# States and adjacency laid out by partition, side masks in two steps, attention with a list for each bank and a last graph in halves

## The chip, the cores and the metric

The kernel runs on the 8 cores of one Trainium2 chip. Each core takes 8 of the 64 graphs and never talks to another. The metric is the device time of the slowest core in microseconds (us). The profile shows one execution: TensorE (PE, its weight loads PEld), VectorE (DVE), ScalarE (ACT), GpSimd (POOL) and SyncE (SP), which issues all DMA.

## The reference

There are 64 graphs of 128 nodes and 384 features, with an adjacency of zeros and ones. Six layers of four kinds follow each other (the second and third kind have two layers each); before each kind the states are normalised and cut at zero, and its result is added to them:

```python
h = jnp.maximum(_layernorm(x), 0.0)
x = x + _L0_gnn_ref(h, adj, ...)      # one directed layer
h = jnp.maximum(_layernorm(x), 0.0)
x = x + _L1_gnn_ref(h, adj, ...)      # two directed layers
h = jnp.maximum(_layernorm(x), 0.0)
x = x + _L2_gnn_ref(h, adj, ...)      # two bilinear layers
h = jnp.maximum(_layernorm(x), 0.0)
x = x + _L3_gnn_ref(h, adj, ...)      # one attention layer, 12 heads of 32
```

- Directed: `u = h @ h.T / sqrt(d)`, softmax, times the adjacency, renormalised by row; the parts above the diagonal, on it and below it meet three projections of h; then a norm with gamma and beta, and relu.
- Bilinear: `u = h W_left h.T` on and above the diagonal, `h W_right h.T` below it, exp, times the adjacency, renormalised by row, times a projection; a norm, and relu.
- Attention: q, k, v of 12 heads; scores plus beta times the adjacency where it is above 0, -9e15 elsewhere; softmax; times v.

## The kernel before

All products with weights are in parts: weights and states are each split into a rounded high part and a low part, and `product` (L116 to L118) runs three matmuls for each (high x high, high x low, low x high). The eight graphs of a core are two halves of four (GROUP). A step t is one layer on one half; there are 12 (STEPS): t = 0 to 5 directed ("D"), 6 to 9 bilinear ("B"), 10 and 11 the attention ("A"). Each engine's program is written out by hand, in order, and waits on semaphores; an engine that waits holds everything behind it. There is no planner.

**Start.** SP loads the states of graphs 0, 1, 2 (`load_first_states`, L306), the first weight matrix in three thirds (L312), the states of graph 3, then biases and the other two matrices, the states of the second half (L318) and the adjacency (L319); its transposed form comes later (L327). In DRAM states and adjacencies are stored graph by graph, so a DMA row is 1536 B of states or 512 B of adjacency. VectorE takes the statistics (L886) and norms (L896) of the first graphs; TensorE transposes them (L355), ScalarE takes the high part (L690), VectorE the low part (L913). For the weights ScalarE rounds each third (L848), GpSimd (L1425) takes the low part of the first third and VectorE (L902) of the other two, after which TensorE starts the first projection.

**Directed steps.** TensorE: projections, scores (L393), cross terms (L403), transposes of the masked scores (L410), convolutions (L419, L420). VectorE: projections out of PSUM (L933), row maxima (L940, L944), masking (L951), transposed masks (L972), the scales (L957 to L966), splitting of later weights (L1002), and `take_d_context`, which is `take_convolution` (L980) followed by `d_norm_stats` (L986 to L991). GpSimd: the power of the variance, scale and shift (L1327 to L1336), gamma and beta (L1341, L1343), for opening layers the pre-norm's power (L1311), and at the end of step 3 `make_side_masks` (L1319, L1321): the adjacency above the diagonal and its transposed form, for all eight graphs, which the bilinear steps multiply with. ScalarE: exponents, pre-norms (L685), norms (L710), high parts.

**From D to B.** In step 5 TensorE transposes graphs 2 and 3 of step 6, runs the last two convolutions and goes on to six mixes (`mix`), each into one of two banks; ScalarE copies a mix out (L748), VectorE subtracts it for the low part (L1099), and mix n waits for mix n - 2 to be emptied. ScalarE's norms of graphs 0 and 1 (L710) stand ahead of the first copy, those of graphs 2 and 3 behind the second and third.

**Into the attention.** VectorE adds the residuals of step 9 (L921), takes the pre-norm's statistics (L876 to L882) and shifts (L908) of the second half; ScalarE norms its four graphs (L685) and then copies values, transposed states and scores.

**Attention.** It runs in 16 units, two for each graph (SETS = 2): six probabilities are transposed (L618) and, woven between them, the outputs of the unit two earlier are made (L633, two rows for each). `OUTPUTS_IN` maps unit v + 2 to these. Head scores of the next graph (L606) come ahead of each even unit. Two banks, the ring, are shared by the attention's fills: T (transposed states), M0 to M5 (queries and keys of the second half), V (values), and O (the outputs of a graph). `RING` lists all of them in order; an entry's bank is its place modulo 2, and `ring_free` (L573) makes it wait until the entry two places ahead has left its bank. Outputs leave when VectorE has run `finish`: a reciprocal (L1244) and a product (L1246). In the list the outputs of graph 6 stand two places behind those of graph 5, and those of graph 7 two places behind those of graph 6. GpSimd adds the result to the states (L1405), for the last graph VectorE does (L1253), and SP stores it (L343).

## Time and profile before

| | us |
|---|---|
| median of 3 runs (lowest, highest) | 385.21 (384.56, 386.75) |
| the profiled execution | 384.98 |
| its span on core 0, the slowest | 383.2 |
| spans of cores 1 to 7 | 379.4, 381.4, 377.6, 377.2, 379.8, 379.3, 378.0 |
| granted clock, core 0 / core 4 | 0.982 / 0.996 |
| busy: PE, PEld, DVE, ACT, POOL | 366.9, 325.4, 295.8, 163.8, 119.6 |

How to read it: the span runs from the first to the last instruction. A timeline row has the start, the duration, engine and line, the operation with output <- inputs, and the count; a bracket at its end says how long the engine stood idle before it and what ended that. Matmuls are pipelined: each is shown longer than the distance to the next. "PEclk" is the granted clock as a share of 2.4 GHz; 0.5 is 1.2 GHz.

### The profile page before, as it was taken

The numbers are of one execution on the slowest core, as the hardware profiler recorded it, in microseconds if no ns is written. First come the engines' busy times: TensorE is split into PE (matmuls) and PEld (weight loads), VectorE is DVE, ScalarE is ACT, GpSimd is POOL, SyncE is SP. The second block draws the span as 40 slices with busy tenths as digits, with TensorE's granted clock in tenths as the row PEclk, the third lists the DMA queues.
The fourth block names the chain that finished last, engine by engine and source line by source line (L and its number), as shares of the span: only waits on it lengthen the run. The fifth ranks groups of instructions, "written<-read, shape, count | busy, mean of one in ns | idle before, by whom it ended". The sixth has DMA issues, their size and how long they took to land.

```text
span 383.2 us, 6513 instructions; the slowest of 8 cores (377.2 to 383.2 us)
## 1 busy us (share of the span) xinstructions
PE 366.9 (96%) x2240; PEld 325.4 (85%) x2240; DVE 295.8 (77%) x971; ACT 163.8 (43%) x365; POOL 119.6 (31%) x203
## 2 busy tenths in 40 slices
PE   6899999999999999999999999999999989999984
PEld 5898898898898998996896897897896868889984
DVE  4789899999689698999686997995997845467612
ACT  3343342352340341244365215345226477688720
POOL 3201861852922953925801000000011370112111
PEclk9999999999999999999999999999999999999966
DMA  7998722002004002200010042000000000000101
GB/s 155 250 263 280 187 90 64 0 2 62 1 2 123 2 1 63 62 2 2 7 56 0 1 115 73 2 0 2 0 1 2 0 2 1 22 23 26 40 21 41
DMA packets 9616, 19.55 MB, mean 51 GB/s; under 512 B 1648, under 2 KB 6640, under 8 KB 9456
## 3 DMA queue, kind: packets, MB, share of 16 engines
q1 hardware_dynamic: 9584, 19.14, 17.8%
q8 instruction: 18, 0.29, 0.3%
q14 instruction: 14, 0.11, 0.1%
HBM read 17.57 MB, written 1.57 MB: 50 GB/s over the span
## 4 chain that ended last, share of the span: by engine, by line
PE 78%; DVE 12%; ACT 4%; issue 3%; DMA 2%; POOL 1%; SPq 1%; DVEq 0%
PE bank L116 19%; PE bank L118 18%; PE bank L117 18%; PE bank L633 5%; PE bank L618 4%; PE bank L420 3%; PE bank L419 3%; PE bank L355 2%; DMA raw_weights<-in_weights 2%; PE bank L393 2%; DVE hT L913 2%; PE bank L606 1%; DVE proj L933 1%; PE bank L541 1%; DVE features L921 1%
## 5 line engine op out<-in xcount | busy, mean ns | idle before, releaser
L116 PE MATMUL bank<-weights_high,hT 128*128 128x384 f32 x288 | 101.6, 353 | 3.5 <-ACT head_value L794 1.8
L118 PE MATMUL bank<-weights_high,hT 128*128 128x384 f32 x288 | 97.3, 338 | 0.0
L117 PE MATMUL bank<-weights_low,hT 128*128 128x384 f32 x288 | 97.0, 337 | 0.0
L116 PEld LDWEIGHTS bank<-weights_high,hT 128*128 128x128 f32 x288 | 54.6, 190 | 5.7 <-ACT head_value L794 2.6
L117 PEld LDWEIGHTS bank<-weights_low,hT 128*128 128x128 f32 x288 | 54.6, 190 | 0.9
L118 PEld LDWEIGHTS bank<-weights_high,hT 128*128 128x128 f32 x288 | 54.5, 189 | 0.0
L933 DVE TENSOR_TENSOR proj<-bank,directed_bias 128x384 f32<-128x384 f32 x72 | 38.9, 550 | 9.6 <-PE bank L118 9.3
L116 PE MATMUL bank<-hT,weights_high 128*128 128x512 f32 x108 | 43.3, 401 | 1.3 <-DVE hT L913 0.9
L118 PE MATMUL bank<-hT,weights_low 128*128 128x512 f32 x108 | 42.2, 390 | 0.0
L117 PE MATMUL bank<-hT,weights_high 128*128 128x512 f32 x108 | 42.1, 390 | 0.0
L710 ACT ACTIVATE h<-h,shift,rstd 128x384 f32<-128x384 f32 x24 | 17.0, 706 | 46.6 <-POOL shift L1336 46.6
L913 DVE SCALAR_TENSOR_TENSOR hT<-bank,hT 128x384 fp32r<-128x384 f32 x48 | 24.8, 551 | 13.0 <-ACT hT L690 13.0
L633 PEld LDWEIGHTS bank<-head_value,probsT 128*128 128x128 f32 x192 | 30.4, 226 | 1.9 <-issue 1.4
L633 PE MATMUL bank<-head_value,probsT 128*128 128x33 f32 x192 | 30.0, 258 | 1.3 <-issue 1.3
L690 ACT ACTIVATE hT<-bank 128x384 fp32r<-128x384 f32 x48 | 21.4, 489 | 21.9 <-PE bank L355 21.9
L1376 POOL TENSOR_TENSOR std<-var,half_const 128x2 f32<-128x2 f32 x8 | 6.1, 766 | 77.1 <-DVE var L1148 77.1
L826 ACT ACTIVATE scores<-scores,minus_max 128x128 f32<-128x128 f32 x96 | 29.9, 392 | 0.0
L618 PE MATMUL bank<-ident,scores 128*128 128x128 f32 x96 | 26.9, 311 | 2.5 <-issue 2.5
L1311 POOL TENSOR_TENSOR pre_rstd<-pre_var,minus_half 128x2 f32<-128x2 f32 x14 | 9.8, 702 | 61.2 <-DVE pre_var L882 61.2
L748 ACT ACTIVATE mixed<-bank 128x512 fp32r<-128x512 f32 x24 | 14.4, 598 | 33.9 <-PE bank L118 33.9
L1327 POOL TENSOR_TENSOR inv<-var,minus_half 128x1 f32<-128x1 f32 x24 | 13.5, 563 | 48.5 <-DVE var L991 48.5
L1343 POOL TENSOR_TENSOR h<-h,directed_beta 128x384 f32<-128x384 f32 x24 | 27.8, 1159 | 1.9
(125 smaller groups left out, 750.5 us busy)
## 6 DMA issues: line engine op xcount, KB each, us to landing
raw_weights<-in_weights SPq DMA_DIRECT2D x17, 576.0 KB, 5.3
out<-features SPq DMA_DIRECT2D x8, 192.0 KB, 1.9
directed_bias<-in_directed_bias SPq DMA_DIRECT2D x1, 1152.0 KB, 18.2
features<-in_x SPq DMA_DIRECT2D x4, 192.0 KB, 4.1
features<-in_x SPq DMA_DIRECT2D x1, 768.0 KB, 13.0
raw_weights<-in_weights SPq DMA_DIRECT2D x3, 192.0 KB, 5.7
directed_bias<-in_directed_bias SPq DMA_DIRECT2D x3, 192.0 KB, 11.3
directed_gamma<-in_directed_gamma SPq DMA_DIRECT2D x1, 576.0 KB, 9.9
```

The source lines that it names most:

```text
L116: pe.matmul(out, left[0], right[0], start=start, stop=False)
L117: pe.matmul(out, left[0], right[1], start=False, stop=False)
L118: return pe.matmul(out, left[1], right[0], start=False, stop=stop)
L618: last = pe.transpose(probsT_bank[bank][:, c * NODES:(c + 1) * NODES], scores[:, g % 2, c * ROW_TILES + tiles[bank], :], ident[:, :])
L633: last = pe.matmul(ring_of(n, f"O{g}")[:, k * WIDE:(k + 1) * WIDE], probsT[:, g % 2, k % ROW_TILES, k // ROW_TILES, :], head_value[:, n, g ...
L690: act.activation(hT[:, t % HALVES, :, 0, g, :], hT_bank_of(t, g)[:, 0:FEATS].rearrange("p (c n) -> p c n", c=CHUNKS), ACT.Relu).then_inc(h ...
L710: act.activation(h[:, t % HALVES, g, :], h[:, t % HALVES, g, :], ACT.Identity, bias=shift[:, g:g + 1], scale=rstd[:, g:g + 1]).then_inc(d_ ...
L748: act.activation(mixed[:, 0, out_chunk, :, side, :], mix_bank[n % 2][:, :].rearrange("p (g n) -> p g n", g=GROUP), ACT.Copy)\
L826: last = act.activation(scores[:, g % 2, k, :], scores[:, g % 2, k, :], ACT.Exp, bias=minus_max[:, g % 2, k // ROW_TILES, j:j + 1], scale= ...
L913: dve.scalar_tensor_tensor(hT[:, t % HALVES, :, 1, g, :], hT_bank_of(t, g)[:, 0:FEATS].rearrange("p (c n) -> p c n", c=CHUNKS), 0.0, hT[:, ...
L933: dve.tensor_tensor(proj[:, g, m, :], w_bank[n % MATS][:, 0:FEATS], d_bias[:, t // HALVES, m, :], ALU.add)\
L1343: pool.tensor_tensor(at, at, d_beta[:, t // HALVES, :], ALU.add)\
```

## The change

- On the host, states and adjacencies of a core are stored node by node (`transpose(1, 0, 2)`), so that a partition's share is one contiguous row: 3072 B for two graphs' states, 6144 B for the second half, 4096 B for an adjacency. The first states come in three loads (graph 0; 1 and 2; 3).
- The first weight matrix is one load; ScalarE rounds its first two thirds, then takes the transposed states of graph 0, then the last third. VectorE takes both low thirds ahead of graph 1's low part.
- The two side masks are made in step 2 and step 4, each once the transposed scores of that step are done.
- In step 5 VectorE empties both first convolutions and the transposed states ahead of the norm's statistics; ScalarE's norms of graphs 2 and 3 move back one mix.
- Ahead of the attention, statistics of the first pair come between the residuals, and ScalarE norms that pair ahead of its last qk copy.
- The ring becomes two lists, one for each bank, written out; the fills M4 and V0 to V3 move forward.
- In unit 15 the transposes come ahead of the outputs instead of between them. The last graph's outputs are made in two banks and finished in two halves.

```diff
+FIRST_LOADS = [(0, 1), (1, 3), (3, 4)]
+SIDE_MASKS = (2, 4)
-FILLS_AHEAD = {SETS * k: [(1, f"M{2 * k}")] for k in range(1, MIXES // 2)}
-FILLS_AFTER = {0: [(1, "M0")], 1: [(1, "M1")]} | {SETS * k: [(1, f"M{2 * k + 1}")] for k in range(1, MIXES // 2)}
-FILLS_AFTER |= {MIXES + 2 * (g + 1): [(1, f"V{g}")] for g in range(GROUP)}
+FILLS_AHEAD = {2: [(1, "M2")]}
+FILLS_AFTER = {0: [(1, "M0")], 1: [(1, "M1")], 2: [(1, "M3")], 3: [(1, "M4")], 4: [(1, "M5")],
+               6: [(1, "V0")], 8: [(1, "V1")], 10: [(1, "V2")], 13: [(1, "V3")]}
-RING = FIRST_FILLS + FILLS_BEFORE
...
+RINGS = [(FIRST_FILLS + FILLS_BEFORE)[bank::2] for bank in range(2)]
+RINGS[0] += [(1, "M0"), (1, "M2"), (1, "M3"), (1, "M4"), (0, "O1"), (1, "V0"), (0, "O3"), (1, "V2"), (1, "O1"), (1, "O3")]
+RINGS[1] += [(1, "M1"), (0, "O0"), (1, "M5"), (0, "O2"), (1, "V1"), (1, "O0"), (1, "V3"), (1, "O2")]
+LAST_GRAPH = (HALVES - 1, GROUP - 1)
...
+        def outputs_bank(n, g, s):
+            return head_bank[0] if (n, g) == LAST_GRAPH and s else ring_of(n, f"O{g}")
...
-            for g in range(GROUP - 1):
-                load_first_states(g)
-            for c in range(CHUNKS):
-                sp.dma_start(raw[:, first_chunk(c)], weights[:, first_chunk(c)]).then_inc(first_raw_in[c], 16)
-            load_first_states(GROUP - 1)
+            load_first_states(0)
+            load_first_states(1)
+            sp.dma_start(raw[:, 0:LAYER // MATS], weights[:, 0:LAYER // MATS]).then_inc(raw_in[0], 16)
+            load_first_states(2)
...
-                if place(n, what) >= 2:
-                    pe.wait_ge(*leaves(*RING[place(n, what) - 2]))
+                ring = RINGS[bank_nth(n, what)]
+                place = ring.index((n, what))
+                if place:
+                    pe.wait_ge(*leaves(*ring[place - 1]))
...
+                    beside = heads and v < UNITS - 1
+                    if beside:
                         begin_outputs(*heads)
                     for i in range(of_unit):
                         transpose_prob(v, i)
-                        if heads:
+                        if beside:
+                            output(*heads, i)
+                    if heads and not beside:
+                        begin_outputs(*heads)
+                        for i in range(of_unit):
                             output(*heads, i)
...
-                        if n in (1, 2):
-                            d_norm(t, n + 1)
+                        if n in (2, 3):
+                            d_norm(t, n)
...
             take_first_high(0)
+            take_first_high(1)
             take_hT_high(0, 0)
-            take_first_high(1)
+            take_first_high(2)
             take_hT_high(0, 1)
-            take_first_high(2)
...
                 else:
+                    take_convolution(t, 0)
+                    take_convolution(t, 1)
                     take_hT_low(t + 1, 2)
                     take_hT_low(t + 1, 3)
-                    take_d_context(t, 2)
-                    take_d_context(t, 3)
+                    take_convolution(t, 2)
+                    d_norm_stats(t, 0)
+                    take_convolution(t, 3)
+                    d_norm_stats(t, 1)
                     for n in range(MIXES):
                         take_mix_low(t + 1, n)
+                        if n in (0, 1):
+                            d_norm_stats(t, n + 2)
...
+            def finish_last():
+                n, g = LAST_GRAPH
+                for part in range(SETS):
...
+                    dve.reciprocal(sums, wide[:, :, :, HEAD]).then_inc(inv_sum_done, 1)
...
+                    dve.tensor_tensor(normed, wide[:, :, :, 0:HEAD], sums.unsqueeze(3).to_broadcast([P, ROWS, TILES, HEAD]), ALU.mult)\
+                       .then_inc(head_out_ready, 1)
...
+                    dve.tensor_tensor(at, normed, at, ALU.add).then_inc(last_y_ready, 1)
...
-                for g in range(GROUP):
-                    residual(FIRST_A - 1, g)
-                for pair in range(PAIRS):
-                    pre_norm_stats(FIRST_A + 1, pair)
-                for pair in range(PAIRS):
-                    pre_shift_of(FIRST_A + 1, pair)
+                residual(FIRST_A - 1, 0)
+                residual(FIRST_A - 1, 1)
+                pre_norm_stats(FIRST_A + 1, 0)
+                residual(FIRST_A - 1, 2)
+                residual(FIRST_A - 1, 3)
+                pre_shift_of(FIRST_A + 1, 0)
+                pre_norm_stats(FIRST_A + 1, 1)
+                pre_shift_of(FIRST_A + 1, 1)
...
+                if t in SIDE_MASKS:
+                    pool.wait_ge(d_dT_in_psum, t + 1)
+                    make_side_mask(SIDE_MASKS.index(t))
                 rstd_and_shift_of(t, 0)
...
-                if t == 3:
-                    make_side_masks()
```

## Rows read from the trace of the kernel before

**Rows 1.** The page's first part: busy us (share of the span) xinstructions

```profile
PE 366.9 (96%) x2240; PEld 325.4 (85%) x2240; DVE 295.8 (77%) x971; ACT 163.8 (43%) x365; POOL 119.6 (31%) x203
```

**Rows 2.** The view of the cores: span and mean granted clock

```profile
core 0: 383.2 us, clock 0.982
...
core 4: 377.2 us, clock 0.996
```

**Rows 3.** Timeline of core 0, start (start us, us, what)

```profile
12.33 0.49 PE L355 MATMUL bank<-ident,h 128*128 128x128 f32 x3
```

**Rows 4.** The same instruction on core 4

```profile
11.04 0.49 PE L355 MATMUL bank<-ident,h 128*128 128x128 f32 x3
```

**Rows 5.** Windows of core 0: length, busy of five engines, PEclk, DMA share, GB/s

```profile
365.00:370.00 5.00, 4.53 (x23) 4.56 (x24) 0.92 (x2) 0.94 (x3) 1.00 (x1) 0.59 0.11 39
...
375.00:380.00 5.00, 4.34 (x24) 4.24 (x24) 0.48 (x3) 0.00 (x0) 0.99 (x1) 0.62 0.11 39
```

**Rows 6.** Timeline of core 0's TensorE, attention

```profile
319.38 0.82 PE L618 MATMUL bank<-ident,scores 128*128 128x128 f32 x6
...
341.36 0.30 PE L618 MATMUL bank<-ident,scores 128*128 128x128 f32 x1 [0.41 <-issue]
...
345.10 0.95 PE L606 MATMUL bank<-qkT 32*128 32x128 f32 x24
...
365.47 0.30 PE L618 MATMUL bank<-ident,scores 128*128 128x128 f32 x1 [1.29 <-issue]
...
375.11 4.34 PE L633 MATMUL bank<-head_value,probsT 128*128 128x33 f32 x24 [1.28 <-issue]
```

**Rows 7.** Timeline of core 4's TensorE, the last outputs

```profile
370.55 2.84 PE L633 MATMUL bank<-head_value,probsT 128*128 128x33 f32 x24 [1.28 <-issue]
```

**Rows 8.** Timeline of core 0's ScalarE, a value's copy

```profile
362.54 0.49 ACT L794 ACTIVATE head_value<-bank 128x384 f32<-128x384 f32 x1 [0.41 <-PE bank L118]
```

**Rows 9.** Timeline of core 0's VectorE, the last graph

```profile
379.75 0.56 DVE L1246 TENSOR_TENSOR h<-bank,inv_sum 128x384 f32<-128x384 f32 x1
```

**Rows 10.** Timeline of core 0 around the second side mask

```profile
133.20 2.40 POOL L1321 TENSOR_TENSOR side_mask<-minus_edge_bias,upper_t 128x1024 f32<-128x1024 f32 x1
...
134.47 1.15 DVE L944 TENSOR_SCALAR row_max<-row_max 128x4 f32<-128x4 f32 x1
...
139.04 0.33 PE L410 MATMUL bank<-ident,e 128*128 128x128 f32 x1 [0.64 <-DVE delta_sum L951]
```

**Rows 11.** Timeline of core 0, end of step 2

```profile
87.55 0.69 POOL L1311 TENSOR_TENSOR pre_rstd<-pre_var,minus_half 128x2 f32<-128x2 f32 x1 [5.87 <-DVE pre_var L882]
...
88.84 1.35 DVE L1002 TENSOR_TENSOR weights_low<-raw_weights,weights_high 128x1152 fp32r<-128x1152 f32 x1
...
94.30 0.33 PE L116 MATMUL bank<-weights_high,hT 128*128 128x384 f32 x1
```

**Rows 12.** Timeline of core 0, from step 5 into step 6

```profile
177.82 1.01 DVE L913 SCALAR_TENSOR_TENSOR hT<-bank,hT 128x384 fp32r<-128x384 f32 x2
...
178.88 0.50 PE L116 MATMUL bank<-hT,weights_high 128*128 128x512 f32 x1 [0.48 <-DVE hT L913]
...
179.25 0.71 ACT L710 ACTIVATE h<-h,shift,rstd 128x384 f32<-128x384 f32 x1 [0.99 <-POOL shift L1336]
...
182.13 0.68 DVE L1099 TENSOR_TENSOR mixed<-bank,mixed 128x512 fp32r<-128x512 f32 x1
```

**Rows 13.** Timeline of core 0, into the attention

```profile
307.03 1.30 ACT L685 ACTIVATE h<-features,pre_shift,pre_rstd 128x384 f32<-128x384 f32 x2 [0.38 <-DVE pre_shift L908]
...
308.76 0.44 PE L116 MATMUL bank<-weights_high,hT 128*128 128x384 f32 x1 [1.34 <-ACT head_value L794]
```

**Rows 14.** The chain that ended last, start (start us, us, what)

```profile
3.13 7.38 DMA raw_weights<-in_weights
```

**Rows 15.** Timeline of core 0, SP's first three issues

```profile
0.81 1.33 SPq L307 DMA_DIRECT2D features<-in_x  x3
```

**Rows 16.** The page's DMA issues: count, KB each, median us from issue to landing

```profile
raw_weights<-in_weights SPq DMA_DIRECT2D x17, 576.0 KB, 5.3
```

More of the change, by code:

```diff
@@ L191, in build @@
             minus_max, inv_sum = sb("minus_max", [P, 2, ROWS, ROW_TILES], stack=one_kind), sb("inv_sum", [P, 2, HEADS], stack=one_kind)
-        x_in = [sem(f"x_in_{g}") for g in range(GROUP)]
+        x_in = [sem(f"x_in_{nth_load}") for nth_load in range(len(FIRST_LOADS))]
         x_later_in, adj_in, adjT_in, first_params_in, params_in = (
@@ L199, in build @@
         raw_in = [sem(f"raw_in_{m}") for m in range(MATS)]
-        first_raw_in = [sem(f"first_raw_in_{c}") for c in range(CHUNKS)]
         first_high_done, first_low_done = sem("first_high_done"), [sem(f"first_low_done_{c}") for c in range(CHUNKS - 1)]
@@ L272, in unit, with bank_nth @@
             return v // SETS // GROUP, v // SETS % GROUP, range(s * TILES, (s + 1) * TILES)
-        def place(n, what):
-            return RING.index((n, what))
+        def bank_nth(n, what):
+            return 0 if (n, what) in RINGS[0] else 1
         def ring_of(n, what):
-            return ring_bank[place(n, what) % 2]
+            return ring_bank[bank_nth(n, what)]
+        def outputs_bank(n, g, s):
+            return head_bank[0] if (n, g) == LAST_GRAPH and s else ring_of(n, f"O{g}")
         def hT_bank_of(t, g):
@@ L629, in begin_outputs @@
                 pe.wait_ge(pT_ready_dve, (n * GROUP + g) * SETS + s + 1)
+                if (n, g) == LAST_GRAPH and s:
+                    pe.wait_ge(heads_ready, GRAPHS * ROW_TILES)
             def output(n, g, s, i):
                 k = i // TILES * ROW_TILES + s * TILES + i % TILES
-                last = pe.matmul(ring_of(n, f"O{g}")[:, k * WIDE:(k + 1) * WIDE], probsT[:, g % 2, k % ROW_TILES, k // ROW_TILES, :],
+                last = pe.matmul(outputs_bank(n, g, s)[:, k * WIDE:(k + 1) * WIDE], probsT[:, g % 2, k % ROW_TILES, k // ROW_TILES, :],
                                  head_value[:, n, g, k, :], start=True, stop=True)
-                if s == SETS - 1 and i == ROWS * TILES - 1:
-                    last.then_inc(out_in_psum, 1)
+                if i == ROWS * TILES - 1:
+                    if s == SETS - 1:
+                        last.then_inc(out_in_psum, 1)
+                    elif (n, g) == LAST_GRAPH:
+                        last.then_inc(last_first_half_in_psum, 1)
             def attention():
@@ L884, in first_stats @@
             def first_stats(g):
-                dve.wait_ge(x_in[g], 16)
+                dve.wait_ge(x_in[[first <= g < end for first, end in FIRST_LOADS].index(True)], 16)
                 dve.bn_stats(pre_stats[:, g, :], features[:, g, :]).then_inc(pre_stats_done, 1)
@@ L1311, in pre_rstd_of, with make_side_mask @@
                 pool.tensor_tensor(pre_rstd[:, two], pre_var[:, two], minus_half[:, two], ALU.pow).then_inc(pre_rstd_done, 1)
-            def make_side_masks():
-                def every(mask):
-                    return mask[:, :].unsqueeze(1).to_broadcast([P, GRAPHS, NODES])
-                pool.wait_ge(adj_in, 16)
-                pool.tensor_tensor(side_mask[:, :, 0, :], adj_t[:, :, :], every(upper), ALU.mult).then_inc(side_mask_ready, 1)
-                pool.wait_ge(adjT_in, 16)
-                pool.tensor_tensor(side_mask[:, :, 1, :], adjT_t[:, :, :], every(upper_t), ALU.mult).then_inc(side_mask_ready, 1)
+            def make_side_mask(side):
+                of_side, loaded, mask = ((adj_t, adj_in, upper), (adjT_t, adjT_in, upper_t))[side]
+                pool.wait_ge(loaded, 16)
+                pool.tensor_tensor(side_mask[:, :, side, :], of_side[:, :, :], mask[:, :].unsqueeze(1).to_broadcast([P, GRAPHS, NODES]),
+                                   ALU.mult).then_inc(side_mask_ready, 1)
             def d_rstd_of(t, g):
@@ L1473, in lay_out @@
     return [{name: np.ascontiguousarray(part) for name, part in
-             (shared | {name: whole[core * GRAPHS:(core + 1) * GRAPHS] for name, whole in split.items()}).items()}
+             (shared | {name: whole[core * GRAPHS:(core + 1) * GRAPHS].transpose(1, 0, 2) for name, whole in split.items()}).items()}
             for core in range(CORES)]
```

60 lines of the change are left out of this document (33 added, 27 removed).

## The prediction

> **What bounds the kernel now.** The first row of the page says that TensorE is busy 96% of the span, with no other engine near it [rows 1]. So an edit pays only where TensorE itself stands still, or where its clock is low. I therefore read next which core is last and with what clock, then TensorE's own timeline for every bracket "idle before".
>
> Core 0 ends at 383.2 us with clock 0.982, core 4, which runs the same program, at 377.2 with 0.996 [rows 2]. The kernel's time is that of the last core, so these 6.0 us matter. 1.3 us of them arise at the start: the transposes of the third graph begin at 12.33 on core 0 [rows 3] and at 11.04 on core 4 [rows 4]. The other 4.7 are at the end, where core 0 is granted 0.59 of the clock in 365 to 370 and 0.62 in 375 to 380, mixtures of the two levels, 2.4 and 1.2 GHz [rows 5]. The fall comes right after TensorE stood still for 1.29 us, and the second one around a wait of 1.28 [rows 6]. The same 24 output matmuls take 4.34 us on core 0 [rows 6] and 2.84 on core 4 [rows 7].
>
> **Two-bank ring, attention (units are half graphs, 16 in all).** The order before is one list over two banks, so a fill waits for whatever stood two places ahead. The waits that come of it are four of about 0.4 (at 332.20, 341.36, 352.49 and 358.98; the second stands in the rows), 1.29 at 365.47 and 1.28 at 375.11 [rows 6]; all wait for VectorE to have divided the outputs of the graph before. With a list for each bank and the value fills moved up:
> - The fill M4 follows M3, which ScalarE emptied long ago, and the outputs of graphs 2, 4 and 5 follow M5, V1 and V2, which are older by a whole unit: -0.4 x 4 = -1.6.
> - Outputs of graph 6 (at 365.47) now follow V3, filled directly before. ScalarE's copy of a value takes 0.49 [rows 8], and with 0.1 each side of it TensorE waits about 0.7 instead of 1.29: -0.6.
> - Outputs of graph 7 follow those of graph 5, long divided, so 1.28 goes whole. The price: in the last unit with transposes these are no longer woven between outputs. Six transposes alone take 0.6 to 0.8 [rows 6], 12 output matmuls 2.84 / 2 = 1.42 [rows 7], together 2.0 to 2.2, where a woven unit takes (345.10 - 341.36) / 2 = 1.87 [rows 6]: +0.3. In return the last probabilities are copied while older outputs run.
> - The last graph in halves: after TensorE's last matmul come a reciprocal, a product of 0.56 [rows 9] and an addition of the same size over 384 columns; only 192 remain. I take 0.2 off each of the two wide ones: -0.4. Bounds: nothing (fixed cost of the instructions) and 0.6.
>
> Sum: -1.6 - 0.6 - 1.28 + 0.3 - 0.4 = -3.6 us, if ScalarE and VectorE keep up. That they can is seen at 341.36 to 345.10, where two units run with no fill between them or behind them, and TensorE goes on to the next head scores without a gap [rows 6]; in the new order every pair but the last has a fill in it.
>
> **Clock.** Of the waits ahead of the low stretches 0.7 and nearly nothing are left, so I expect the clock to stay at 2.4 GHz until the last outputs. These are now some 36 output matmuls with nothing between them, 4.3 us, the thinnest work there is; the clock may fall in them. I charge core 0 one microsecond in place of 4.7: -3.7. The ends are 0 and -4.7.
>
> **Side masks.** GpSimd makes both back to back; the second takes 2.40 us from 133.20, and VectorE's scaling of 4 columns, begun at 134.47, takes 1.15 and ends with it; the masked scores come late and TensorE waits 0.64 at 139.04 [rows 10]. After the change the first mask runs in step 2, behind the second pre-norm scale on GpSimd, which ends at 88.24 [rows 11], the second in step 4 behind the transposed scores, when VectorE's next operations read PSUM. The wait goes: -0.7, the two other delayed transposes beside it counted. Behind the first mask on GpSimd stands the scale of step 2's first graph, which needs VectorE's statistics from after the split; the mask is done by 90.7. On VectorE the split of weights at 88.84 may stand behind it, at most until 90.7, 1.8 us. What TensorE misses first is the bank that VectorE empties after the split and the scales. The split ends at 90.2, the refill begins near 94.3 [rows 11]; of these 4.1 us the scales and the emptying take about 1.9 by my estimate, so 2.2 of cover hide the 1.8: price 0, and 1.8 if the cover is gone. The Trainium skill ("SBUF — State Buffer", Who interferes with whom) has it that a VectorE instruction with two SBUF inputs and a GpSimd instruction that reads SBUF exclude each other for the whole instruction; by that rule the split really loses the 1.8 us and the change's placing in step 2 is the worse one, but the sum stays, since the cover is longer.
>
> **Last directed step into the first bilinear one.** TensorE waits for VectorE's low part of the transposed states at 178.88, 0.48 idle, and the transposed product ahead of it is drawn out as well [rows 12]. The change puts two norm statistics (about 1.05 each) behind these, so this wait goes: -0.9. But the statistics feed GpSimd's shift, and ScalarE has the norm of graph 1 in its queue before the first copy of a mix. That norm starts at 179.25 today [rows 12]; about 2.1 later it ends at 182.05, the copy and the 0.68 subtraction bring 183.4, where today the subtraction ends at 182.81 [rows 12]. The third mix waits for that bank. So the wait moves two mixes on and grows: net +0.4. Bounds -0.9 and +0.8.
>
> **Into the attention.** TensorE waits 1.34 at 308.76 for ScalarE's copy of a value, which stands behind the norms of graphs 2 and 3 begun at 307.03, these behind VectorE's second shift [rows 13]. The change brings the norms of graphs 0 and 1 forward, but the second shift still comes after four residuals and both statistics: the same work, the same time. 0, with +0.2 if the reordered pair makes the last qk copy late, -0.5 if GpSimd is quicker.
>
> **Start.** Weights of the first matrix came in thirds, the last one issued at 3.13 and landed 7.38 later, at 10.51 [rows 14]; the transposes followed at 12.33 [rows 3]. Now it is one load in the third slot, at 0.81 + 2 x 0.45 = 1.7 [rows 15]. A load of this size takes 5.3 in the median when the queue is empty [rows 16]: 7.0 is the lower end. It stands behind 576 KB of states, so I take 8.3; the upper end is 9.5. But nothing of it can be used before all has landed: three ScalarE copies (1.35), five VectorE operations (two lows of the states take 1.01 [rows 12], so 2.5) and the wait for the norm make 4.1, against 1.8 behind the last third before. 8.3 + 4.1 = 12.4 and for a core with a late load 12.8, against 12.33: +0.5. Ends -1.2 and +1.5. The other loads in wider rows (adjacencies, second half of the states) have nobody waiting: 0.
>
> **Sum** against the profiled execution: 383.2 - 3.6 - 3.7 - 0.7 + 0.4 + 0 + 0.5 = 376.1 us span. That execution took 384.98, 1.8 more than its span, and is 0.2 below the median. So 377.9, and with the median 378.1; I say 378.0.
>
> **Rivals.**
> - The clock's cost stays (0.20). For: the thin last outputs are one unbroken run now, and a wait is left at graph 6. Against: on core 4 the same waits cost nothing. 378.0 + 3.7 = 381.7.
> - Everything lands well (0.15): load at 7.0 (-1.7) and the wait of the third mix does not come (-1.0): 375.3.
> - ScalarE becomes the bound in the attention (0.08): the small waits (1.6) come back as waits for exponents. For: TensorE's units get denser by all that is saved, and ScalarE's work stays. Against: the pair without a fill [rows 6]. 378.0 + 1.6 = 379.6.
> - Slower (0.04): the one wide load lands as late as the last third did, at 10.5. Then TensorE has nothing from its warm-up to 13, the start costs 2.2 instead of 0.5, and if the clock falls to 1.2 GHz there for some 14 us of span, 7 more; with the end's clock cost unchanged, 378.0 + 1.7 + 7 + 3.7 = 390.4. It decides from 9.1 us of loss against the forecast. Against: the clock stays at full through today's gaps at the start.
>
> **How the numbers follow.** The forecast has 0.53, the rivals 0.20, 0.15, 0.08 and 0.04. 0.5%, 1.9 us, is about what a measurement of this kernel tells from no change. The range takes in the first three rivals with part of their spread: 374.6 to 382.4. Within 0.5% (383.3 to 387.1) lies the first rival together with a late load and a dear third mix: 0.06. Slower: 0.04. Faster: 0.90.
>
> **What would show it.** TensorE's timeline: no wait ahead of units 4, 6, 10, 12; one of about 0.7 ahead of unit 14, none ahead of the last outputs; core 0's clock at 1.00 to 370. Masks of 2.4 us in steps 2 and 4 and no wait at the fourth transposed score. A wait before the third mix near 182. Transposes of the third graph at 12 to 13. Wrong if the clock still falls after unit 14, or if a fill waits in a new place.

## The result, and the profile after

The changed kernel takes 380.29 us in the median of 4 runs (379.82 to 380.38) beside 385.04 for the kernel before (384.56 to 386.75): a ratio of 0.9866, 95% interval 0.9835 to 0.9898. 4.8 us are gone, where 7.0 were predicted. (Of runs e9 and e12 below one disturbed run each is left out of the median.) The profiled execution took 380.38, 1.8 more than its span. The page's first part, then the view of the cores (span, granted clock), which answers to [rows 2]:

```profile
PE 364.2 (96%) x2240; PEld 323.4 (85%) x2240; DVE 295.2 (78%) x974; ACT 163.5 (43%) x365; POOL 120.0 (32%) x203
```

```profile
core 0: 376.8 us, clock 0.992
...
core 4: 378.6 us, clock 0.988
```

Core 0 fell by 6.4 us; core 4, which had been the quickest at 377.2, rose to 378.6 and now sets the time. To see where, I took from TensorE's timeline of all eight cores the first instruction of a few places that both kernels have, and the distance from one to the next (us):

| from the place ahead to ... | before, core 0 | before, median | after, core 0 | after, median | after, core 4 |
|---|---|---|---|---|---|
| cross terms of step 0 | 22.51 | 21.57 | 24.37 | 24.81 | 24.85 |
| cross terms of step 4 | 110.27 | 110.39 | 110.27 | 110.27 | 110.27 |
| cross terms of step 5 (masks) | 28.47 | 28.45 | 27.57 | 27.57 | 27.57 |
| transposed delta, step 6 (D to B) | 40.67 | 40.67 | 41.62 | 41.62 | 41.61 |
| transposed delta, step 9 | 84.56 | 84.41 | 84.37 | 84.53 | 84.59 |
| first head scores | 19.52 | 19.52 | 19.56 | 19.56 | 19.56 |
| second head scores (entry) | 9.71 | 9.73 | 9.96 | 9.94 | 11.14 |
| end (attention) | 67.54 | 64.78 | 59.07 | 59.08 | 59.04 |

Three places gave time back, all of them ahead of the attention.

**Start.** The chain that ended last has the load; then ScalarE's, then TensorE's timeline on core 0, then windows (length, busy of five engines, PEclk, DMA share, GB/s), to set beside [rows 14] and [rows 3]:

```profile
1.70 7.31 DMA raw_weights<-in_weights
```

```profile
9.03 0.94 ACT L868 ACTIVATE weights_high<-raw_weights 128x384 fp32r<-128x384 f32 x2 [6.95 <-DMA raw_weights<-in_weights]
```

```profile
10.99 0.44 PE L118 MATMUL bank<-weights_high,hT 128*128 128x384 f32 x1 [3.04 <-DVE hT L933]
...
13.19 0.84 PE L361 MATMUL bank<-ident,h 128*128 128x128 f32 x3
```

```profile
11.00:14.00 3.00, 3.00 (x13) 2.55 (x14) 2.77 (x9) 0.14 (x1) 0.79 (x1) 0.75 0.97 303
14.00:17.00 3.00, 3.00 (x15) 2.96 (x14) 1.49 (x3) 0.60 (x2) 1.35 (x5) 0.68 1.01 289
```

The load landed at 9.0, TensorE stood still for 3.04 us, and 1.5 us after it had begun again its clock fell to 1.2 GHz: the windows at 0.75 and 0.68 are mixtures of the two levels, and the transposes of the third graph take 0.84 where they took 0.49. Seven of the eight cores show such a fall. On core 3 no fall is recorded, and it is late all the same:

```profile
14.30 0.84 PE L361 MATMUL bank<-ident,h 128*128 128x128 f32 x3
```

The same 0.84 as on core 0, with a granted clock of 1.00 from 11 to 17 us: at the start a core can work at the pace of 1.2 GHz without the granted clock showing it.

**From D to B.** TensorE, then ScalarE, core 0:

```profile
182.62 0.39 PE L119 MATMUL bank<-hT,weights_high 128*128 128x512 f32 x1
182.84 0.39 PE L120 MATMUL bank<-hT,weights_low 128*128 128x512 f32 x1
184.88 0.50 PE L118 MATMUL bank<-hT,weights_high 128*128 128x512 f32 x1 [1.65 <-DVE mixed L1125]
```

```profile
182.92 0.71 ACT L728 ACTIVATE h<-h,shift,rstd 128x384 f32<-128x384 f32 x1 [1.34 <-POOL shift L1377]
183.53 1.06 ACT L766 ACTIVATE mixed<-bank 128x512 fp32r<-128x512 f32 x2
```

The wait at 178.88 [rows 12] is gone, and the one ahead of the third mix is 1.65. Between the two starts lie 2.04 us where the two ahead lie 0.22 apart, so 1.8 are lost: the bracket is the smaller number, since the matmul ahead of a wait is shown longer than its distance to the next.

**Entry into the attention.** TensorE and ScalarE on core 0, and a window of core 4:

```profile
310.76 0.44 PE L118 MATMUL bank<-weights_high,hT 128*128 128x384 f32 x1 [1.58 <-ACT head_value L814]
```

```profile
309.03 1.31 ACT L703 ACTIVATE h<-features,pre_shift,pre_rstd 128x384 f32<-128x384 f32 x2 [1.32 <-DVE pre_shift L928]
```

```profile
310.00:315.00 5.00, 3.56 (x12) 3.20 (x12) 2.77 (x23) 3.10 (x8) 5.00 (x6) 0.67 0.00 0
```

The wait of [rows 13] is 1.58 for 1.34, and on core 4 alone the clock fell behind it: 1.2 us.

**Attention.** TensorE on core 0, then its windows, to set beside [rows 6] and [rows 5]; then VectorE's last two operations:

```profile
366.55 0.30 PE L626 MATMUL bank<-ident,scores 128*128 128x128 f32 x1 [0.63 <-ACT head_value L814]
...
368.27 1.22 PE L626 MATMUL bank<-ident,scores 128*128 128x128 f32 x6
...
369.32 4.11 PE L643 MATMUL bank<-head_value,probsT 128*128 128x33 f32 x36
```

```profile
365.00:370.00 5.00, 4.23 (x37) 3.70 (x36) 1.51 (x3) 2.43 (x7) 0.99 (x1) 1.00 0.11 39
370.00:375.00 5.00, 3.43 (x31) 3.31 (x30) 2.69 (x9) 0.00 (x0) 0.99 (x1) 0.93 0.11 39
```

```profile
373.70 0.36 DVE L1292 TENSOR_TENSOR h<-bank,inv_sum 128x192 f32<-128x192 f32 x1
...
374.17 0.36 DVE L1296 TENSOR_TENSOR features<-h,features 128x192 f32<-128x192 f32 x1
```

The four waits of 0.4 are gone, 0.63 is left ahead of unit 14, none ahead of the last outputs, and the clock is 1.00 where it was 0.59. All eight cores now need 59.0 to 59.6 for this stretch, where they needed 62.9 to 67.5. The rest is not free of the clock, though. The 36 last outputs take 4.11 on core 0 at full clock and 4.55 on core 3, whose clock falls inside them. In the nine profiled executions of this study whose attention is this one, the stretch is above 59.2 on 27 of 72 cores and above 60.0 on 6. The worst is core 0 of run e6 below, which was the slowest core of that execution; TensorE, then its window:

```profile
368.17 5.67 PE L643 MATMUL bank<-head_value,probsT 128*128 128x33 f32 x36
```

```profile
370.00:375.00 5.00, 3.84 (x21) 3.70 (x20) 2.28 (x7) 0.00 (x0) 0.99 (x1) 0.54 0.11 39
```

**Masks.** GpSimd, VectorE, and TensorE's transposes of step 4, core 0:

```profile
90.06 2.36 POOL L1361 TENSOR_TENSOR side_mask<-adj_t,upper 128x1024 f32<-128x1024 f32 x1
```

```profile
90.63 1.82 DVE L928 SCALAR_TENSOR_TENSOR pre_shift<-pre_mv,pre_rstd 128x2 f32<-128x2 f32 x1
...
92.36 1.34 DVE L1022 TENSOR_TENSOR weights_low<-raw_weights,weights_high 128x1152 fp32r<-128x1152 f32 x1
```

```profile
139.77 0.60 PE L416 MATMUL bank<-ident,e 128*128 128x128 f32 x4
```

The wait at the fourth transposed score [rows 10] is gone. The first mask holds VectorE: a shift of two columns, 0.15 elsewhere, takes 1.82 and ends with it. TensorE doesn't notice: 110.27 us to step 4 as before.

### The profile page after: what moved, and what is told of

It is laid out like the page before. It is cut to its first block, busy times and chain, and to the rows that moved or that the text cites. A ratio compares the mean times of both kernels' runs of the same rounds, so it can differ in the third digit from the quotient of the medians.

```text
span 378.6 us, 6516 instructions; the slowest of 8 cores (376.8 to 378.6 us)
## 1 busy us (share of the span) xinstructions
PE 364.2 (96%) x2240; PEld 323.4 (85%) x2240; DVE 295.2 (78%) x974; ACT 163.5 (43%) x365; POOL 120.0 (32%) x203
## 4 chain that ended last, share of the span: by engine, by line
PE 83%; DVE 6%; ACT 5%; DMA 2%; issue 1%; POOL 1%; SPq 0%; DVEq 0%
PE bank L118 20%; PE bank L120 19%; PE bank L119 19%; PE bank L426 4%; PE bank L425 4%; PE bank L643 4%; PE bank L626 3%; PE bank L361 3%; PE bank L399 2%; DMA raw_weights<-in_weights 2%; PE bank L614 2%; DVE h L1195 1%; PE bank L547 1%; ACT h L703 1%; DVE hT L933 1%
## 5 line engine op out<-in xcount | busy, mean ns | idle before, releaser
L118 PEld LDWEIGHTS bank<-hT,weights_high 128*128 128x128 f32 x108 | 20.3, 188 | 9.1 <-DVE hT L933 2.8
L703 ACT ACTIVATE h<-features,pre_shift,pre_rstd 128x384 f32<-128x384 f32 x28 | 18.3, 703 | 21.1 <-DVE pre_shift L928 20.9
L643 PEld LDWEIGHTS bank<-head_value,probsT 128*128 128x128 f32 x192 | 26.9, 205 | 0.4
```

The costliest lines, as they stand in the source:

```text
L118: pe.matmul(out, left[0], right[0], start=start, stop=False)
L643: last = pe.matmul(outputs_bank(n, g, s)[:, k * WIDE:(k + 1) * WIDE], probsT[:, g % 2, k % ROW_TILES, k // ROW_TILES, :], head_value[:, n, ...
L703: act.activation(h[:, t % HALVES, g, :], features[:, graph(t, g), :], ACT.Identity, bias=pre_shift[:, g:g + 1], scale=pre_rstd[:, g:g + 1] ...
```

## Experiments

All verdicts by the same places of TensorE's timeline; "median" is that of the eight cores. Times are medians of 4 runs unless said (6: of 10, 11: of 3); ratios are to the kernel before on the same chip. "Run 4" is the experiment with that number here, "run e7" the one with that label.

**1. The start undone (e1_start_thirds)**

```diff
-            sp.dma_start(raw[:, 0:LAYER // MATS], weights[:, 0:LAYER // MATS]).then_inc(raw_in[0], 16)
-            load_first_states(2)
+            load_first_states(2)
+            for c in range(CHUNKS):
+                sp.dma_start(raw[:, first_chunk(c)], weights[:, first_chunk(c)]).then_inc(first_raw_in[c], 16)
+            load_first_states(3)
```

> The changed kernel with its start put back as it was: the first weight matrix in thirds, the first states graph by graph, ScalarE's and VectorE's old order there; the layout by partition stays. Theory: the late start of the changed kernel (TensorE stands still 3.04 us until 10.99, and the clock then falls to 1.2 GHz for some 3 us) comes from the one weight load, of which nothing can be used before all is there. Then the cross terms of step 0 begin near 21.6 on the median core as they did before the change (24.8 in the changed kernel), no clock of 1.2 GHz before 20 us, and the time is 380.3 - 2.7 = 377.6. Rival: the wider rows, not the load's size, make the loads land late: cross terms at 23.5 or later, 379.5 or more.

Measured: 378.42, ratio 0.9821 (0.9786 to 0.9855). Cross terms at 21.70 in the median, on no core later than 22.24, no 1.2 GHz before 300 us. ScalarE's first rounding, then TensorE, on core 0:

```profile
7.83 0.52 ACT L871 ACTIVATE weights_high<-raw_weights 128x384 fp32r<-128x384 f32 x1 [5.74 <-DMA raw_weights<-in_weights]
```

```profile
9.57 0.41 PE L118 MATMUL bank<-weights_high,hT 128*128 128x384 f32 x1 [1.46 <-POOL weights_low L1470]
...
11.69 0.49 PE L364 MATMUL bank<-ident,h 128*128 128x128 f32 x3
```

So the layout by partition is not the cause: with it and the old start the cross terms come as in the kernel before (21.57). The edit puts back the cut of the loads and, with it, the width of their rows (one graph, a third of the matrix) and the engines' old order. The order by itself is worth little (run 11); the width was not tried alone. What the rows show speaks for the size: ScalarE starts on the first third at 7.83 and on the last at 9.67, and on the one load at 9.03, so the one load is no slower as a whole, but its first third is of no use 1.2 us longer. The price in time is 1.9 us, less than the 3.1 between the two medians of cross terms. Part of those 3.1 is luck: the profiled execution (377.26) was the quickest of the four, the others took 378.3 to 378.7, and in run e7, whose start is that of the kernel before to the letter, five of eight cores show a 1.2 GHz stretch near 10 to 15 us and their cross terms at 23.2 to 23.8. Over all profiled executions of this study, cross terms later than 23.0 stand on 7 of 32 cores with thirds and on 68 of 72 with the one load (run e2 left out).

**2. The start's wait filled (e2_start_filled)**

```diff
-                keep_clock(1)
+                keep_clock(1 + 12)
```

> The changed kernel with 12 more matmuls of the kind that warms TensorE up (0.24 us each, results used by nobody) between the second states' transposes and the first product: 2.9 us of work inside a wait of 3.04. Theory: the 1.2 GHz stretch at the start follows from that idle stretch. Then the first product still begins at 11.0 on core 0, the clock is 1.00 throughout the first 20 us, the cross terms come 1.2 earlier than in the changed kernel (median core 23.6 for 24.8), the time is 379.1. Rival: the clock falls whatever goes ahead of the first dense products: cross terms at 24.8, 380.3, or a little later from the added work.

Measured: 380.40, ratio 0.9879 (0.9847 to 0.9912): no gain in time, though the median of the cross terms fell to 23.66 as the theory said, and no core shows a fall at the start. Core 0's timeline, then core 1's with a window:

```profile
7.73 0.55 PE L361 MATMUL bank<-ident,h 128*128 128x128 f32 x3 [0.44 <-DVE h L916]
8.11 3.07 PE L430 MATMUL bank<-ident 128*128 128x128 f32 x26
11.39 0.45 PE L118 MATMUL bank<-weights_high,hT 128*128 128x384 f32 x1 [0.21 <-DVE hT L933]
```

```profile
8.45 0.85 PE L361 MATMUL bank<-ident,h 128*128 128x128 f32 x3
9.09 4.45 PE L430 MATMUL bank<-ident 128*128 128x128 f32 x26
13.29 0.42 PE L118 MATMUL bank<-weights_high,hT 128*128 128x384 f32 x1
```

```profile
9.00:12.00 3.00, 3.00 (x16) 3.00 (x15) 1.26 (x5) 2.10 (x5) 1.38 (x2) 1.00 1.00 293
```

On cores 1 and 2 three transposes ahead of the filling take 0.85, as they do at 1.2 GHz (0.84 above), and not the 0.55 of core 0: TensorE had not yet come up to its full pace, though the granted clock reads 1.00. The filling then takes 4.45 us for 3.07 and itself makes the first product late. The cross terms of these two cores stand at 25.07 and 24.73, and one of them sets the time. On the other six the filled wait is followed by no fall, as the theory has it; as a remedy the filling is worth nothing.

**3. The first mix ahead of the norm (e3_first_mix_first)**

```diff
                     d_norm(t, 0)
+                    take_mix_high(t + 1, 0)
                     d_norm(t, 1)
-                    for n in range(MIXES):
+                    for n in range(1, MIXES):
```

> The changed kernel with one edit: in step 5 ScalarE copies the first mix of step 6 ahead of the norm of graph 1, not behind it. Theory: the wait of 1.65 us ahead of the third mix is that norm's place in ScalarE's queue (it starts at 182.92, the copy only at 183.53, though the mix is done at about 181). Then this wait goes to 0.2 or less, the stretch from the cross terms of step 5 to the transposed delta of step 6 shrinks from 41.6 to 40.0, and the time is 380.3 - 1.6 = 378.7. Rival: the wait only moves to the fourth mix, whose bank is copied behind the same norm, and what the norm feeds comes late: 41 or more, 380.0.

Measured: 379.33, ratio 0.9847 (0.9808 to 0.9885); the stretch is 41.20, only 0.4 less. The wait ahead of the third mix is gone, and another has come. TensorE, then ScalarE, core 0:

```profile
190.53 0.50 PE L118 MATMUL bank<-hT,weights_high 128*128 128x512 f32 x1 [1.20 <-DVE mixed L1126]
```

```profile
188.56 0.71 ACT L728 ACTIVATE h<-h,shift,rstd 128x384 f32<-128x384 f32 x1 [2.67 <-POOL shift L1378]
189.17 0.58 ACT L767 ACTIVATE mixed<-bank 128x512 fp32r<-128x512 f32 x1
```

Neither side had the place right: it is the sixth mix, whose bank the fourth copy empties; that copy stands behind the norm of graph 2, which waits 2.67 for GpSimd.

**4. The same, with the later norms moved back too (e5_mix_order_2)**

```diff
+                    take_mix_high(t + 1, 0)
                     d_norm(t, 1)
-                    for n in range(MIXES):
+                    for n in range(1, MIXES):
                         take_mix_high(t + 1, n)
-                        if n in (2, 3):
-                            d_norm(t, n)
+                        if n in (3, 4):
+                            d_norm(t, n - 1)
```

> The changed kernel with ScalarE's order in step 5 edited twice: the first mix is copied ahead of the norm of graph 1 (as in the run e3_first_mix_first), and the norms of graphs 2 and 3 stand behind the fourth and fifth copy instead of the third and fourth. In e3 the norm of graph 2 could start only at 188.56 (GpSimd's shift ended 188.5), the fourth copy stood behind it and TensorE waited 1.20 ahead of the sixth mix. Theory: that place is all that held back the rest; the stretch from the cross terms of step 5 to the transposed delta of step 6 falls from 41.6 (41.2 in e3) to 40.0, time 378.8. Rival: the later norms of graphs 2 and 3 make the residuals or GpSimd late, and TensorE waits in another place: 41 or more.

Measured: 378.45, ratio 0.9815 (0.9772 to 0.9858); the stretch is 39.68, 1.9 less than in the changed kernel and 1.0 less than before the change. No wait is left among the six mixes. So together with this order of ScalarE, VectorE's new order is good by 1.0; with ScalarE's norms where the change has them it is a loss of 0.95. (The kernel before with ScalarE's order alone was not run, so the 1.0 is not split between the two.)

**5. ScalarE's order at the entry (e6_entry_order)**

```diff
-                pre_norm(FIRST_A + 1, (2, 3))
                 for g in range(GROUP):
                     take(*FILLS_BEFORE[2 * g])
                     take(*FILLS_BEFORE[2 * g + 1])
-                    head_exponent(g // TILES, (g % TILES,))
+                    if g:
+                        head_exponent((g - 1) // TILES, ((g - 1) % TILES,))
+                    else:
+                        pre_norm(FIRST_A + 1, (2, 3))
+                head_exponent((GROUP - 1) // TILES, ((GROUP - 1) % TILES,))
```

> The changed kernel with ScalarE's order at the entry into the attention edited: the first value and the first transposed states of the second half are copied ahead of the norms of graphs 2 and 3 and not behind them, and each of the four groups of exponents stands one graph later. Theory: TensorE's wait of 1.58 at 310.76 is that place in ScalarE's queue; the first value is in its bank at about 307.7. Then the stretch from the first to the second head scores falls from 9.95 to 8.3 or less, time 380.3 - 1.7 = 378.6, and no core shows 1.2 GHz near 310, as one of eight does in the changed kernel. Rival: the norms, 0.6 later, or the exponents hold up the copies behind them, and the stretch only falls to 9.4.

Measured: 378.96, ratio 0.9818 (0.9770 to 0.9867); the stretch is 8.11 on every core. ScalarE, core 0:

```profile
308.53 0.49 ACT L814 ACTIVATE head_value<-bank 128x384 f32<-128x384 f32 x1
```

The value's copy no longer stands behind the norms (it started at 310.24, now at 308.53), and no core loses its clock there. Where the wait of 1.58 stands (ten profiled executions), the stretch is above 11 on 15 of 80 cores; with the wait of 1.34 (before, e7) or with none (e6, e9) on none of 32. That a wait of 1.34 is harmless is not shown by this: it stands on 16 cores alone. The time fell by 1.3 and not by 1.7; in the profiled execution core 0, the slowest, lost 1.6 to a fall of the clock inside the last outputs (the row of 5.67 above).

**6. One list again (e4_one_list)**

```diff
+RINGS = [RING[bank::2] for bank in range(2)]
-                    beside = heads and v < UNITS - 1
+                    beside = heads
```

(with `RING`, `FILLS_AHEAD` and `FILLS_AFTER` of the kernel before)

> The changed kernel with the ring as before: one list over two banks, the old fill times, unit 15's outputs woven between its transposes; the last graph in halves stays. Both theories: from the second head scores to the end the waits come back, 59.05 + 3.3 = 62.4 us. Theory: the 1.2 GHz stretches at the end follow from the waits of 1.29 and 1.28 ahead of graph 6's and graph 7's outputs; then some of the cores need 64 to 67 for this stretch (before the change four cores of eight were above 64), and the slowest core takes 380.3 + 3.3 + 2 = 385.6 or more. Rival: the clock at the end has to do with something else that the change removed (load in the last steps, start): all cores at 62.4, time 383.6.

Measured: 388.19 (385.95 to 388.85), ratio 1.0073 (1.0049 to 1.0097). One core needs 62.48 for the last stretch, the other seven 64.7 to 65.9; before the change it was five of eight above 64, not four. Core 0:

```profile
367.69 0.30 PE L630 MATMUL bank<-ident,scores 128*128 128x128 f32 x1 [1.28 <-issue]
...
375.75 4.75 PE L647 MATMUL bank<-head_value,probsT 128*128 128x33 f32 x24 [1.28 <-issue]
```

The change without its list is slower than the kernel before: the list is what pays for the rest. With unit 15 unwoven, as the change has it, it is worth 3.4 us on a core at full clock (62.48 - 59.08), and with the clock 7.9 in time (388.19 - 380.29).

**7. The waits filled in the kernel before (e7_before_filled_waits)**

```diff
+                    if v == UNITS - 2:
+                        fill_wait(5)
                     if heads:
                         begin_outputs(*heads)
...
                 for v in range(UNITS, UNITS + SETS):
+                    if v == UNITS:
+                        fill_wait(5)
```

> The kernel before, with 5 unused matmuls of 0.24 us (128 columns into a part of a bank that nobody reads) ahead of graph 6's first outputs and 5 ahead of graph 7's: 1.2 us of work in each of the waits of 1.29 and 1.28, so TensorE is busy and ends no sooner by it. Theory: the clock at the end falls because of these two waits. Then all cores need 62.9 from the second head scores to the end, as the two best of the kernel before (62.9 to 67.5 there), and the slowest core falls by 3 or more: 385.0 - 3 = 382. Rival: the clock falls for another reason, the thin outputs for instance: four or more cores above 64, time 385.0.

Measured: 381.81, ratio 0.9897 (0.9857 to 0.9938). All eight cores need 62.87 to 63.13. Core 0's timeline and window:

```profile
365.09 1.36 PE L640 MATMUL bank<-ident 128*128 128x128 f32 x10
...
373.04 2.84 PE L633 MATMUL bank<-head_value,probsT 128*128 128x33 f32 x24
```

```profile
365.00:370.00 5.00, 4.91 (x41) 4.72 (x41) 1.81 (x4) 2.02 (x7) 1.00 (x1) 1.00 0.11 39
```

No wait is shorter by this, only filled, and the clock stays at 2.4 GHz: the same 24 outputs take 2.84 instead of 4.34 [rows 6]. That the two waits draw the clock down in the kernel before is shown, and that its thin outputs do so without them is refuted.

**8. Both masks in step 3 (e8_masks_in_step_3)**

```diff
-SIDE_MASKS = (2, 4)
+SIDE_MASKS = ()
...
                 rstd_and_shift_of(t, 3)
+                if t == 3:
+                    make_side_mask(0)
+                    make_side_mask(1)
```

> The changed kernel with both side masks made at the end of step 3, as before the change, and no wait for the transposed scores ahead of them. Theory: the stretch from the cross terms of step 4 to those of step 5 goes back from 27.57 to 28.47 us and nothing else moves: 380.3 + 0.9 = 381.2. Rival: the split in step 2 or the queue of step 4 paid for part of that, and steps 2 to 4 get shorter by 0.3 or more, net 0.6 or less.

Measured: 381.10, ratio 0.9879 (0.9839 to 0.9919). The stretch to step 5 is 28.45 again, that to step 4 unchanged (110.27); the next is 41.41 for 41.62, so 0.2 of the masks' gain of 0.9 is given back. It lies in the wait ahead of the third mix, 1.42 here where the changed kernel has 1.65; why is not shown. Core 0:

```profile
185.74 0.50 PE L118 MATMUL bank<-hT,weights_high 128*128 128x512 f32 x1 [1.42 <-DVE mixed L1125]
```

**9. Unit 15 woven (e10_unit_15_woven)**

```diff
-                    beside = heads and v < UNITS - 1
+                    beside = heads
```

> The changed kernel with unit 15 woven again, outputs between its transposes as in the other units. Theory (the step of the prediction): an unwoven unit costs TensorE 0.3 more than a woven one, so the stretch from the second head scores to the end falls from 59.08 to 58.8. Rival: woven, the last probabilities leave their banks later, and the outputs of graph 7, now without any wait ahead of them, begin to wait for these copies: 59.3 or more.

Measured: 379.58, ratio 0.9846 (0.9825 to 0.9867); the stretch is 58.49 on all cores, 0.6 less. No wait comes for the last probabilities. Taking the weaving out was a loss of its own. Nor does the clock fall inside the last outputs on any of the eight cores here; whether the weaving does that, eight cores do not say.

**10. The last graph whole (e11_last_graph_whole)**

```diff
-                for part in range(SETS):
-                    tiles = slice(part * TILES, (part + 1) * TILES)
+                wide = ring_of(n, f"O{g}")[:, 0:HEADS * WIDE].rearrange("p (k n) -> p k n", k=HEADS)
```

(with one reciprocal, one product and one addition, and all its outputs in one bank)

> The changed kernel with the last graph finished in one piece, its outputs in one bank, one reciprocal, one product and one addition. Theory: 0.4 us more behind TensorE's last matmul (two operations over 384 columns in place of two over 192), so the stretch from the second head scores to the end is 59.5, the time 380.7. Rival: the fixed cost of an instruction and the store behind it dominate: 59.2 or less.

Measured: 380.85, ratio 0.9881 (0.9865 to 0.9898); the stretch is 59.53, 0.45 more. VectorE, core 0:

```profile
373.57 0.56 DVE L1278 TENSOR_TENSOR h<-bank,inv_sum 128x384 f32<-128x384 f32 x1
...
374.24 0.56 DVE L1283 TENSOR_TENSOR features<-h,features 128x384 f32<-128x384 f32 x1
```

**11. States ahead of the weights (e12_states_first)**

```diff
             take_hT_high(0, 0)
+            take_hT_high(0, 1)
+            take_first_high(0)
+            take_first_high(1)
             take_first_high(2)
```

(with the copies of the first two thirds taken out ahead of these lines; VectorE's low part of graph 1 also stands ahead of its two weight differences)

> The changed kernel, still with the one weight load, with ScalarE's copies of the transposed states of graphs 0 and 1 ahead of its three weight copies, and VectorE's low part of graph 1 ahead of its two weight differences. The states are in their banks at 6.3 and 7.7, the weights land at 9.0. Theory: of the 4.2 us between landing (9.0) and the third graph's transposes (13.2 on core 0) about 0.9 is this order; the transposes begin near 12.3, the first product at 10.65, the time is 380.3 - 0.9 = 379.4. Rival: GpSimd's low part of the first third, which ends at 10.63, and the clock, which falls anyway after the idle stretch, leave 0.3 or less: 380.0.

Measured: 380.44 (3 runs), ratio 0.9875 (0.9852 to 0.9897): no gain. The cross terms stand at 24.45 for 24.81. Core 0:

```profile
10.97 0.66 PE L118 MATMUL bank<-weights_high,hT 128*128 128x384 f32 x1 [2.46 <-POOL weights_low L1467]
```

GpSimd's low part ends at 10.83 here, and the first product comes no earlier. The rival holds: with one load the first product waits for the landing (9.2 here) and for ScalarE's and GpSimd's work on the first third (1.6), whatever stands beside.

**12. The three edits together (e9_combined)**: the diffs of 1, 4 and 5.

> The changed kernel with three edits that ran alone before: the start in thirds (e1_start_thirds, 1.9 us off), ScalarE's order in step 5 (e5_mix_order_2, 1.8 off) and at the entry into the attention (e6_entry_order, 1.3 off). Theory: they lie in three separate stretches of TensorE's time and add up: 380.3 - 5.0 = 375.3, with 39.7 us from the cross terms of step 5 to the transposed delta of step 6 and 8.1 between the first two head scores. Rival: what sets the slowest core is mostly the clock at the start, which has a chance on every core, and the slowest of eight moves less: 376.5 or more.

Measured: 375.0 (373.4 to 375.7), ratio 0.9724 (0.9690 to 0.9758): 5.3 us less than the changed kernel, 10.0 less than before. The slowest and the quickest core:

```profile
core 2: 373.1 us, clock 0.991
...
core 4: 370.7 us, clock 0.996
```

The stretches are 39.70, 8.12 and 59.24, as alone. Core 2 is one of the two on which the clock still fell at the start (cross terms at 23.92). This version beats both kernels; unit 15 woven would by run 9 take another 0.6, which was not run with it.

## Why the prediction was right and where it was wrong

**Ring: right, the size close.** -3.6 was predicted; on a core with full clock the stretch went from 62.90 to 59.08, -3.8. Inside it unit 15 costs 0.6 where 0.3 stood (run 9: its six transposes take 1.05, from 368.27 to 369.32, where 0.6 to 0.8 stood), the halves bring 0.45 for 0.4 (run 10), and the list 3.4 + 0.6 = 4.0 where 1.6 + 0.6 + 1.28 = 3.5 stood: the sum was made of brackets, which here fall some 0.1 each short of what is lost. The wait ahead of unit 14 is 0.63 for 0.7.

**Clock at the end: right in the main.** On core 0 the stretch fell by 8.47, of which 3.82 are the ring; 4.65 are the clock, all that was lost there. The one microsecond charged for thin outputs did not come on core 0 or on the slowest core, and that is luck of the execution: on 6 of 72 cores with this attention the fall inside the last outputs costs 1.0 to 1.6, on core 3 here 0.5. Runs 6 and 7 show the mechanism of the two waits from both sides, so the first rival (the whole of the clock's cost stays) is out; its reason, the one unbroken run of thin outputs, is right for a part of the cores.

**Masks: right.** -0.9 for -0.7 in step 4, and 0.2 of it lost again ahead of the third mix (run 8), which nobody foresaw: -0.7 net. The cover was put to the test and held: VectorE lost 1.82 - 0.15 = 1.7 us behind the first mask, where "at most 1.8" stood, in the shift and not in the split. That is the rule of the Trainium skill ("SBUF — State Buffer", Who interferes with whom) that the prediction weighed, and the trace agrees; TensorE lost nothing by it.

**D to B: the mechanism right, the size wrong.** +0.4 was predicted with 0.8 as the upper bound; it is +0.95, of which 0.2 goes with the masks (run 8). The step that failed is "about 2.1 later it ends at 182.05". Two norm statistics were counted, not the third convolution and the wait for the low parts, which now stand ahead of them on VectorE too: set back by the 0.9 that the whole kernel is late there, the norm starts at 182.0, 2.8 later than before the change. Run 4 shows that the place of the norms, which the diff moved only in part, made the loss.

**Entry: nearly right.** 0 was predicted with +0.2 as a bound; it is +0.23 on most cores. That the longer wait can cost a core its clock, 1.2 us on core 4, was not in it.

**Start: wrong.** "8.3 + 4.1 = 12.4" and +0.5 became 9.0 + 4.2 = 13.2, and the cross terms +1.9 on core 0 and +3.2 in the median; run 1 prices it at 1.9 of time. Two steps failed. The landing was taken 0.7 too early. And the clock was left out: "the clock stays at full through today's gaps at the start" was true of that one execution, whose longest gap there was 1.08 us; the new one is 3.04. That half of the slower rival came true without the late load that it was tied to. With this the slowest core changed as well: the working followed core 0, which was late at the start by chance of that execution, and the gain at the end brought it below the others.

**The books on the slowest core.** Its span is 378.6 where 376.1 stood: start +1.9 (24.85 for 22.51 + 0.5), D to B +0.55, entry and its clock +1.4, against the end's clock -0.95 and ring and masks -0.4 together. That makes 2.5.

## What to carry to other kernels

Read a wait of the bounding engine as two prices, the wait and the clock that may fall after it, and ask of every edit whether it makes one long wait out of several short ones. Filling a wait kept the clock (run 7, all eight cores); where TensorE was still at its lower pace the filling itself became the bound (run 2, two cores). On an engine that works in order, put each copy that frees a bank ahead of the norms that wait for another engine: two such reorderings, found in the rows of the changed kernel, brought more than half as much as the whole change.

## What was not expected of the hardware

- A fall of the clock need not begin in the wait: on core 0 TensorE stood still until 10.99, worked at full clock until 12.5 and then fell. Which cores fall differs from execution to execution of one program: 15 of 80 behind a wait of 1.58 at the entry; at the start 42 of 72 with the one load, where the longest wait is 1.1 to 3.2 us, and 7 of 32 with thirds, where it is 0.3 to 2.1.
- An idle bracket can be less than what is lost: 1.65 for 1.8 ahead of the third mix.
- A VectorE operation on two columns took 1.82 us beside GpSimd's mask (0.15 elsewhere). It works the other way too: beside VectorE's residuals GpSimd's power took 0.93 where it takes 0.69, and VectorE's shift starts as this ends, at 305.63. With 0.69 it could have started some 0.2 sooner, an estimate from these rows, which is what the entry's wait grew by; no run tests it:

```profile
304.66 0.93 POOL L1356 TENSOR_TENSOR pre_rstd<-pre_var,minus_half 128x2 f32<-128x2 f32 x1 [4.26 <-DVE pre_var L902]
```
